# The weighted value sweep of an attention layer: one-hot slots, PSUM banks, weight buffers and the places of two VectorE steps

### What is the reference?

```python
def transformer_conv(x, src, dst, Wq, bq, Wk, bk, Wv, bv, Ws, bs, H, C, concat):
    q = (x @ Wq + bq).reshape(n, H, C)
    k = (x @ Wk + bk).reshape(n, H, C)
    v = (x @ Wv + bv).reshape(n, H, C)
    alpha = jnp.einsum('ehc,ehc->eh', q[dst], k[src]) / jnp.sqrt(jnp.float32(C))
    ...
    out = jax.ops.segment_sum(p[:, :, None] * v[src], dst, num_segments=n)
    out = out / denom[:, :, None]
...
h = transformer_conv(x, src, dst, Wq1, bq1, Wk1, bk1, Wv1, bv1, Ws1, bs1, H1, C1, True)
```

### What was edited?

The sweep's one-hots get eight slots, laid over `big`, where four stood in `work`. All eight PSUM banks are used in turn. The tile weights, which had two buffers shared with another sweep, get four of their own, and GpSimd refills them at tile 2 of a half without waiting for a product. VectorE makes the first heads four tiles ahead of the add instead of two: before add 0 (for tiles 4 and 5), before add 4 (tiles 0 and 1 of the next half, right behind the plain one-hots that follow add 3) and before add 6 (tiles 2 and 3 of the next half). Before, they stood before add 0, before add 2 and before add 6. The number of instructions and what they compute stay the same.

```diff
--- before.py
+++ after.py
@@ -131,7 +131,8 @@
         relB = carve(10240, [2, HU * P], bf16)
         ohT = carve(8192, [2, HU * P])
         ohTq = carve(4480, [2, HU * P], bf16)
-        ohw = carve(4480, [4, 512])
+        ohw = view(bigf, 0, [8, 512])
+        tile_w = view(bigf, 4096, [S4, HU, 5])
         prod = carve(5504, [4, 512])
         ohv = carve(8192, [2 * HU, P])
         mixed = carve(10240, [4, P])
@@ -733,22 +734,19 @@
             nc.gpsimd.memset(accf[:, 0:HALF_ACC], 0.0).then_inc(ph("L2C_zeroed"), 1)
 
             def tile_weights(i, h):
-                s = h % 2
-                nc.gpsimd.tensor_copy(relw[:, s, :, 0:1], rec[1][:, tiles_of(i, h), 1:2]).then_inc(ph("L2C_weights"), 1)
-                nc.gpsimd.tensor_copy(relw[:, s, :, 1:5], alpha[:, tiles_of(i, h), :]).then_inc(ph("L2C_weights"), 1)
+                nc.gpsimd.tensor_copy(tile_w[:, h, :, 0:1], rec[1][:, tiles_of(i, h), 1:2]).then_inc(ph("L2C_weights"), 1)
+                nc.gpsimd.tensor_copy(tile_w[:, h, :, 1:5], alpha[:, tiles_of(i, h), :]).then_inc(ph("L2C_weights"), 1)
 
             def last_head(i, h, nxt):
-                s = h % 2
                 m = half_no(i, h)
                 gate(ph("L2C_weights"), m * 2 + 2)
                 for k in range(HU):
-                    if k == 4 and nxt:
-                        gate(ph("L2C_product"), m * HU + 4)
+                    if k == 2 and nxt:
                         tile_weights(*nxt)
                     if k in OTHERS:
                         gate(ph("L2C_product"), m * HU + k + 1)
-                        nc.gpsimd.tensor_scalar(ohw[:, k % 4, 3 * P:4 * P], iota_f[:, :], relw[:, s, k, 0:1],
-                                                relw[:, s, k, 4:5], ALU.is_equal, ALU.mult).then_inc(ph("L2C_helped"), 1)
+                        nc.gpsimd.tensor_scalar(ohw[:, k, 3 * P:4 * P], iota_f[:, :], tile_w[:, h, k, 0:1],
+                                                tile_w[:, h, k, 4:5], ALU.is_equal, ALU.mult).then_inc(ph("L2C_helped"), 1)
 
             tile_weights(0, 0)
             with pool.Fori(0, G - 1) as i:
@@ -1308,8 +1306,8 @@
                 dve.wait_ge(ph("L2C_weights"), m * 2 + 2)
                 dve.wait_ge(ph("L2C_plain"), m + 1)
                 dve.wait_ge(ph("L2C_product"), m * HU + k + 2)
-                V.tensor_tensor(ohw[:, k % 4:k % 4 + 2, 0:P], ohm[:, s * HU + k:s * HU + k + 2, :],
-                                relw[:, s, k:k + 2, 1:2].to_broadcast([P, 2, P]), ALU.mult).then_inc(ph("L2C_onehot"), 1)
+                V.tensor_tensor(ohw[:, k:k + 2, 0:P], ohm[:, s * HU + k:s * HU + k + 2, :],
+                                tile_w[:, h, k:k + 2, 1:2].to_broadcast([P, 2, P]), ALU.mult).then_inc(ph("L2C_onehot"), 1)
 
             def values_l2c(i, h, nxt):
 
@@ -1318,16 +1316,16 @@
                 blocks = loaded_blocks(mybir.EngineType.DVE, 1, i, h)
 
                 def add(k):
-                    dve.wait_ge(ph("L2C_product"), m * HU + k + 1 + 4)
+                    dve.wait_ge(ph("L2C_product"), m * HU + k + 1 + HU)
                     part = acc[:, ds(blocks[k], 1), :]
-                    V.tensor_tensor(part, part, ps[:, k % 4, :].unsqueeze(1), ALU.add).then_inc(ph("L2C_added"), 1)
+                    V.tensor_tensor(part, part, ps[:, k, :].unsqueeze(1), ALU.add).then_inc(ph("L2C_added"), 1)
 
                 for k in range(HU):
-                    if k in (0, 2):
-                        first_head(i, h, k + 2)
-                    elif k == HU - 2 and nxt:
-                        first_head(*nxt, 0)
-                    dve.wait_ge(ph("L2C_added"), m * HU + k + 4)
+                    if k == 0:
+                        first_head(i, h, 4)
+                    elif k in (4, 6) and nxt:
+                        first_head(*nxt, k - 4)
+                    dve.wait_ge(ph("L2C_added"), m * HU + k + HU)
                     add(k)
                     if k == 3 and nxt:
                         plain_one_hots(*nxt)
@@ -1337,8 +1335,9 @@
             dve.wait_ge(ph("L2C_zeroed"), 1)
             plain_one_hots(0, 0)
             first_head(0, 0, 0)
+            first_head(0, 0, 2)
             with_next(dve, values_l2c)
-            dve.wait_ge(ph("L2C_added"), G * U + 4)
+            dve.wait_ge(ph("L2C_added"), G * U + HU)
             dve.sem_inc(ph("kept"), 1)
 
 
@@ -1632,8 +1631,8 @@
                 for k in range(HU):
                     act.wait_ge(ph("L2C_product"), m * HU + k + 1)
                     for hd in (0,) * (k >= HU - 2) + (1, 2) + (3,) * (k in BY_ACT):
-                        ins = A.activation(ohw[:, k % 4, hd * P:(hd + 1) * P], ohm[:, s * HU + k, :], ACT.Copy,
-                                           scale=relw[:, s, k, 1 + hd:2 + hd])
+                        ins = A.activation(ohw[:, k, hd * P:(hd + 1) * P], ohm[:, s * HU + k, :], ACT.Copy,
+                                           scale=tile_w[:, h, k, 1 + hd:2 + hd])
                     ins.then_inc(ph("L2C_scaled"), 1)
 
             each_half(act, weigh_heads)
@@ -2014,8 +2013,8 @@
             each_half(pe, queries_l2a)
             softmax(1, 4, False)
 
-            pe.sem_inc(ph("L2C_product"), 4)
-            pe.sem_inc(ph("L2C_added"), 4)
+            pe.sem_inc(ph("L2C_product"), HU)
+            pe.sem_inc(ph("L2C_added"), HU)
             pe.wait_ge(ph("sm_back"), 4)
 
             def values_l2c(i, h):
@@ -2028,8 +2027,8 @@
                         pe.wait_ge(ph("L2C_onehot"), m * 3 + k // 2 + 1)
                     pe.wait_ge(ph("L2C_scaled"), m * HU + k + 1)
                     pe.wait_ge(ph("L2C_added"), m * HU + k + 1)
-                    M.matmul(ps[:, k % 4, :], ring[:, h * HU + k, :], ohw[:, k % 4, :], start=True, stop=True).then_inc(ph("L2C_product"), 1)
-                pe.wait_ge(ph("L2C_product"), m * HU + HU + 4)
+                    M.matmul(ps[:, k, :], ring[:, h * HU + k, :], ohw[:, k, :], start=True, stop=True).then_inc(ph("L2C_product"), 1)
+                pe.wait_ge(ph("L2C_product"), m * HU + HU + HU)
                 pe.sem_inc(ph("ring_free"), 1)
 
             each_half(pe, values_l2c)
```

### What did one profiled run look like?

The page is one execution under the profiler, slowest core; times in us unless marked ns, Lnnn a source line. Parts: engine busy times, 40 slices in busy tenths (PEclk is TensorE's granted clock), DMA queues, the critical chain, the costliest instruction groups (busy, mean ns, idle before and its releaser), DMA issues.

```text
span 7493.9 us, 76636 instructions
## 1 busy us (share of the span) xinstructions
PE 3117.2 (42%) x16751; PEld 2137.5 (29%) x16761; DVE 3069.0 (41%) x6041; ACT 1005.4 (13%) x3605; POOL 4176.8 (56%) x4732
## 2 busy tenths in 40 slices
PE   2111344442321114523345656588865543333233
PEld 2111334342321104413332222233533322222232
DVE  7222872222211105823335655888245563334011
ACT  1000210000000000000003333477200002222000
POOL 2666017776777773056645555377255556664675
PEclk9999655555555555555557777799977775555566
DMA  1000121112111003322332223222133332322112
GB/s 43 21 22 15 30 63 45 45 45 26 22 23 11 1 1 83 74 57 69 70 60 85 85 89 85 54 59 59 47 89 102 102 86 79 86 80 51 45 46 46
DMA packets 240808, 411.80 MB, mean 55 GB/s; under 512 B 93461, under 2 KB 119554, under 8 KB 240642
## 3 DMA queue, kind: packets, MB, share of 16 engines
q0 software_dynamic: 132896, 235.87, 14.2%
q1 hardware_dynamic: 107850, 175.23, 8.2%
HBM read 363.52 MB, written 47.30 MB: 55 GB/s over the span
## 4 chain that ended last, share of the span: by engine, by line
issue 31%; another core or an unknown queue 23%; DVE 20%; PE 12%; POOL 8%; DVEq 2%; ACT 1%; DMA 1%; POOLq 0%; ACTq 0%; SPq 0%; PEldq 0%
POOL work L687 8%; PE ps L2010 2%; PE ps L2089 2%; DVE acc L1323 2%; DVE work L1267 2%; PE ps L2079 1%; PE ps L2119 1%; DVE work L1055 1%; DVE alpha L1079 1%; DVE work L815 1%; PE ps L2044 1%; DVE aS L1389 1%; PE ps L1850 1%; DVE ps L1396 1%
## 5 line engine op out<-in xcount | busy, mean ns | idle before, releaser
L687 POOL DMA_INDIRECT work<-t_v,idx_slot x1248 | 1261.4, 1011 | 561.9 <-issue 345.4
L687 POOL DMA_INDIRECT work<-t_h,idx_slot x832 | 810.0, 974 | 534.3 <-DVEq L1273 243.9
L1785 PE MATMUL ps<-work 128*128 128x128 f32 (+1 forms) x2496 | 650.7, 437 | 1043.0 <-issue 559.6
L1785 PEld LDWEIGHTS ps<-work 128*128 128x128 f32 x2496 | 577.8, 323 | 1089.4 <-issue 1067.9
L917 DVE TENSOR_TENSOR work<-rec_d,iota_f 128x1024 f32<-128x1024 f32 (+1 forms) x208 | 253.8, 1224 | 919.7 <-remote 682.5
L2010 PE MATMUL ps<-big,work 128*128 x832 | 472.5, 712 | 301.8 <-DVE work L1267 156.1
L687 POOL DMA_INDIRECT work<-t_k,idx_slot x416 | 399.5, 960 | 303.8 <-DVEq L1402 178.0
L917 DVE TENSOR_TENSOR work<-rec_s,iota_f 128x1024 bf16<-128x1024 f32 x104 | 127.4, 1225 | 990.5 <-remote 799.0
L687 POOL DMA_INDIRECT work<-t_xl,idx_slot x416 | 418.9, 1007 | 195.8 <-issue 128.7
L648 POOL DMA_INDIRECT rec_by_dst<-sc_rec_d,sc_idx x400 | 395.5, 989 | 149.8 <-issue 121.9
L648 POOL DMA_INDIRECT rec_by_src<-sc_rec_s,sc_idx x400 | 390.1, 975 | 116.4 <-issue 111.1
(11 more groups left out here) (392 smaller groups left out, 6213.4 us busy)
## 6 DMA issues: line engine op xcount, KB each, us to landing
work<-relT_by_dst SPq DMA_DIRECT2D x156, 256.0 KB
rows_of_h_by_position<-work SPq DMA_DIRECT2D x52, 512.0 KB
work<-rows_of_h_by_position SPq DMA_DIRECT2D x52, 512.0 KB
work<-t_v,idx_slot POOLq DMA_INDIRECT x1248
work<-relT_by_src SPq DMA_DIRECT2D x52, 256.0 KB
work<-dloT_by_src SPq DMA_DIRECT2D x52, 256.0 KB
work<-t_h,idx_slot POOLq DMA_INDIRECT x832
work<-loT_src SPq DMA_DIRECT2D x50, 256.0 KB
```

Source lines behind the costliest of these rows:

```text
L687: nc.gpsimd.indirect_dma_start(landing[:, h * HU + k, 0:width], None, table, bass.IndirectOffsetOnAxis(ap=idx_slot[:, h * HU + k:h * HU + ...
L1785: ins = M.matmul(psum_blocks[:, ds(b, 1), 0:width], oh[:, s, :], ring[:, h * HU + k, 0:width].unsqueeze(1), start=False, stop=False)
```

### How fast was the old version?

| what | value |
|---|---|
| time, median of 3 executions | 7513.57 us (7498.33 to 7513.98) |
| the profiled execution's own time | 7495.73 us |
| its span | 7493.9 us |
| stretch of L2031 in it, first start to last start | 4811.7 to 5270.5 us |
| 5020 to 5120 us: PE, DVE, ACT, POOL busy | 84.66, 83.17, 70.85, 71.68 us of 100 |
| the same stretch: granted TensorE clock | 1.00 |
| DVE busy over the whole span | 3069.0 us (41%) |
| POOL busy over the whole span | 4176.8 us (56%) |

### What was predicted before the run?

The prediction took VectorE to bound the sweep: 0.64 us a half over 52 halves added 33 us, deeper buffers gave back 5 us, so +28 us on 7513.57 us made 7541 us, between 7518 and 7556 us.

### Faster or slower?

About level: a run takes 0.42% more time than it did.

| | before | after |
|---|---|---|
| median of 14 executions each | 7502.22 us | 7531.28 us |
| lowest to highest | 7480.85 to 7527.45 us | 7516.48 to 7549.16 us |
| ratio, with its 95% interval | | 1.0042 (1.003 to 1.0055) |
| span of the profiled execution | 7493.9 us | 7528.2 us |
| stretch from the first to the last add | 457.3 us | 486.7 us |

The account below looks back on a forecast made before the run.

Parts of the forecast that it names:

- VectorE bounds the sweep: Sweep of some 459 us: VectorE's steps fill 7.9 us of each 8.74 us half, and the rest is not want of products.
- One more pair of adds that meet: Adds 1 and 2 lose the first head between them, so add 2 directly follows add 1: +0.32 us a half.
- The fresh read: First head right behind the plain one-hots must wait for their end, starting after about 1.45 instead of 1.13 us: +0.32 us a half.
- the 0.23 us: Idle of an add directly following an add, four times a half; also added to the plain one-hots' 1.22 us.
- 5 us given back by deeper slots: VectorE's waits for TensorE, 2.8 + 11.4 us in the sweep, shrink with deeper buffers: say 5 us saved.
- The strongest rival: First heads' 17.2 us issue idle and TensorE's 14.2 us go, self-waits mostly overlap: near 7490 us; over 0.2% faster given 6%.

### Why was the prediction right?

It forecast 7541 us, +28 us, and the kernel took 7531.28 us against 7502.22 us: +29.1 us by the medians, +31.5 us by the ratio of 1.0042 (1.003 to 1.0055). The mechanism was right. That the size came out so close is luck in part, since two terms that were too large went against each other.

**The main cause.** The sweep is bound by VectorE, and the change puts VectorE's steps in an order in which two more of them wait for the step right before them in each half of eight tiles. The steps are eight adds, one making of the half's plain one-hots, and three first heads, each of which weighs the plain one-hots of two tiles. The stretch below is the time from the first to the last of the 416 adds. With only one first head moved to stand behind the plain one-hots, and the old four slots and four banks kept, the stretch from the first to the last add grew from 457.3 to 486.4 us and the time by a ratio of 1.0038 (1.0026 to 1.0049). With the new slots, banks and weight buffers kept and only the old order put back, the stretch was 459.4 us and the ratio 1.0004 (0.9993 to 1.0015). The changed kernel has 486.7 us.

**VectorE bounds the sweep: right.** The prediction took it from a half of 8.74 us in which VectorE's steps and its waits for itself leave no room. The changed kernel's half is 9.32 us with no more work in it. An order in which three pairs of adds follow directly on each other, where the kernel before has four, took 8.52 us (stretch 445.2 us, ratio 0.9981, interval 0.9971 to 0.999).

**One more pair of adds that meet, 0.32 us a half: right.** An add right behind an add starts 0.92 us after it, a step that does not wait for it 0.60 us after it. With five such pairs, and no first head right behind the plain one-hots, the stretch was 475.4 us, 16.0 us over the same slots in the old order; 52 halves of 0.32 us are 16.6 us.

**The fresh read, another 0.32 us: right in kind, too large.** A first head now reads the plain one-hots right after they are written. The prediction added the adds' self-wait of 0.23 us to the 1.22 us of the plain one-hots, 1.45 us. The first head started 1.36 to 1.39 us after them, so the step costs 0.23 to 0.26 us over the 1.13 us of an independent add. The kernel without it, but with five meeting pairs, was 11.3 us shorter in its stretch than the changed one; 52 x 0.32 us would have been 16.6 us.

**What the 0.23 us are.** The prediction took them for the price of the wait, and so carried them over to the first head. The trace of the kernel before shows more. Register instructions of VectorE's own queue count as idle, and two of them stand before each add in the loop:

```profile
L1321 DVEq ALU_OP  x384: 40/40/45, 4812.7 to 5239.0; - x192
L1323 DVEq FUSED_REGOPS  x416: 57/57/64, 4813.9 to 5271.2; - x139
```

The wait for the add before is carried by the first of the two. Between two adds that meet, the first add ends at 5033.54 us, the 40 ns start at 5033.57, the 57 ns at 5033.66, and the second add at 5033.77. In the last turn, which is written out behind the loop, only the 57 ns are left, and an add there starts 0.14 us after the end of the one before it. In the softmax before the sweep a step carries its wait itself, with nothing between. It starts 0.03 us after the end of the step that it waits for, as in 263 of the 285 such pairs of the trace (0.03 to 0.04 us):

```profile
4775.30 0.76 DVE L1156 SCALAR_TENSOR_TENSOR acc<-acc,ps 104x512 f32<-104x512 f32 x1 [0.48 <-PE ps L1924]
4776.10 0.76 DVE L1157 SCALAR_TENSOR_TENSOR acc<-acc,ps 104x512 f32<-104x512 f32 x1
```

Behind the plain one-hots one register instruction of 53 ns stands between, and the first head starts 0.14 us after their end. So of the 0.32 us a pair the larger part, some 0.2 us, is register work that is exposed because it stands behind the wait. That is read from traces of one order of instructions; no run moved the register work ahead of the wait.

The Trainium skill, in "VectorE: DVE Perf Modes", section "The DRAIN you can't avoid", reports that eight chained VectorE copies took the same time with a semaphore after each as with one after the last, and says that the semaphore costs nothing extra there. By that both terms would be nothing and the sweep would have stayed at 457 us. The traces disagree, 0.92 against 0.60 us after the same add, though some 0.2 us of it is the register work and not the semaphore; the measurement decides. The Trainium skill, in "Perfetto Trace Analysis", section "DVE / Act Engine Instruction", puts the point from which the next instruction may begin its reads ahead of the write's acknowledgement and the semaphore's update. The overlap of independent steps in the rows agrees: a first head starts 0.60 us after the start of an add of 0.69 us.

**5 us given back by deeper slots: wrong.** VectorE's waits put down to TensorE were 14.2 us before and 14.8 us after. Most of it is no want of products. Eleven idle times of 0.96 to 1.00 us before a first head make up 10.7 of the 11.4 us that first heads waited for TensorE by name. They fall where the loop of four halves turns, once every four halves, which makes that half 0.52 us longer (9.25 against 8.74 us before, 9.83 against 9.31 us after); the other 0.44 us each half has. Eight slots do not change it. This error of 5 us and the fresh read's excess of about 5 us went against each other. The forecast was 16.6 + 16.6 - 5 = 28 us; measured are 16.0 us for the adds that meet, 11.3 us for the fresh read and 2.1 us with the new slots, 29.4 us.

**The strongest rival did not come.** It took the 17.2 us that first heads idled for issue as hidden want of slots, which would go, and had the time near 7490 us. They stayed: 16.7 us in the changed kernel, 17.6 us with the old order in the new slots.

**What stays open.** The 2 us between the stretch's 29.4 us and the ratio's 31.5 us are within the interval of the ratio. The new slots have 2.1 us of the stretch (459.4 against 457.3 us, one profile each); what makes them is not known.

### What carries over to other kernels?

Where one in-order engine bounds a stage, count its pairs of steps in which the second waits for the first, and put independent steps between them; deeper buffers for the other engines gave nothing here. Here moving three short steps apart was worth 12.1 us of the stretch against the kernel before and 41.5 us against the changed one (445.2 us against 457.3 and 486.7 us), and eight slots with eight banks at the old order were worth none. When steps are moved, check also the distance to their consumer: the same two first heads one add later made the adds wait 16.0 us for products in place of 3.7 us, and lengthened the stretch from 475.4 to 482.6 us.

Look also at what the engine's queue does between a wait and the step that waited. Here the address and a semaphore count of each add are worked out in registers behind the wait for the add before. Working them out ahead of it could take up to 0.2 us off each of the 192 pairs that meet in the loop of the kernel before, some 38 us: an estimate from 0.23 us less 0.03 us, untried, and only as long as TensorE does not take over as the bound.

### What did the runs show of the hardware?

- A wait of VectorE for its own last step costs time that an independent step does not pay, and the cost goes with the register instructions between the wait and the step. The idle behind the end of the last step was 0.23 us with two of them (add to add in the loop, 0.92 against 0.60 us from start to start), 0.14 us with one (add to add behind the loop; plain one-hots to the first head that reads them), 0.03 us with none (steps of the softmax). A wait for an add older than the last step was free: with one first head between two adds, the second add started mostly 0.33 to 0.38 us after that first head's start.
- Reading eight block numbers into registers put 1.13 us between the start of add 7 and the first head after it, 0.44 us of it idle. Two loads of 0.34 us each do it, one behind the other, the first of them begun while add 7 still runs:

```profile
L385 DVEq TENSOR_LOAD <-block_of_tile_d x104: 340/342/608, 4811.2 to 5264.4; - x104
```

- This idle is put down to issue in one kernel and to TensorE or GpSimd in another: before first heads it sums to 28.6 us in the kernel before (17.2 issue, 11.4 TensorE), to 28.4 us after (16.7, 11.3 and 0.4 GpSimd) and to 28.2 us with both first heads before add 6 (5.4, 15.1, 5.8 + 1.9). These are the parts that the view gives a name; the changed kernel's 35.3 us hold 6.9 us more without one, which fit its fresh reads (0.14 us each, 52 times, is 7.3 us). The named sum stays and the name wanders, so a releaser's name on an idle of constant length is weak evidence that the length is its doing.
- TensorE's granted clock was 1.00 over the sweep in six of the eight kernels. With both first heads of the next half before add 6, TensorE idled 2.0 to 2.2 us for a first head in 27 of some 43 halves (4850 to 5255 us); its clock stood at the lower level of 1.2 GHz (0.50) in stretches of 3.4 us, and the mean over the sweep was 0.94. With both before add 5 the mean was 0.98.
- In kernels with the new slots one half in four is about 0.1 us longer than its neighbours (8.84 against 8.76 us with the old order). No run here looks into why.
